# Gate rows loaded third and spread by a product in the warm-up, with new call orders and banks

**Profiler page.** How to read it: one execution, slowest core, us unless ns; L and a number is a source line. 1 busy time by engine, 2 the same in 40 slices (tenths; PEclk the granted TensorE clock), 3 DMA queues, 4 the chain that set the end, 5 groups by cost and what they waited for, 6 DMA issues and landing times.

```text
span 100.1 us, 2183 instructions; the slowest of 8 cores (99.0 to 100.1 us)
## 1 busy us (share of the span) xinstructions
PE 95.2 (95%) x764; PEld 86.5 (86%) x764; DVE 74.9 (75%) x202; ACT 64.7 (65%) x128; POOL 38.5 (39%) x53
## 2 busy tenths in 40 slices
PE   5999799999999999999999999999999999999990
PEld 3769689999999999999796889898968999999980
DVE  0468499468693999999998999999966557167831
ACT  6142899969457948979859798799874002278300
POOL 7120200645519054899964352684042430000000
PEclk9999999999999999999999999999999999999999
DMA  1989999400000000000000000000000000001111
GB/s 45 198 249 307 297 287 278 168 0 0 3 0 7 3 0 0 0 0 7 0 0 0 0 10 0 0 0 3 7 0 0 0 0 0 7 0 52 52 42 63
DMA packets 2720, 5.21 MB, mean 52 GB/s; under 512 B 275, under 2 KB 1427, under 8 KB 2710
## 3 DMA queue, kind: packets, MB, share of 16 engines
q1 hardware_dynamic: 2710, 5.08, 17.5%
HBM read 4.56 MB, written 0.52 MB: 51 GB/s over the span
## 4 chain that ended last, share of the span: by engine, by line
PE 86%; DMA 8%; SPq 2%; issue 1%; ACT 1%; DVE 0%
PE bank L268 56%; DMA stage_ab<-in_wa 8%; PE bank L959 7%; PE bank L909 4%; PE bank L799 4%; PE bank L442 3%; PE bank L544 2%; PE bank L836 2%; PE bank L905 2%; PE bank L784 1%; SPq L992 1%; SPq L988 1%; PE bank L951 1%; ACT hidf L512 1%; PE bank L870 1%
## 5 line engine op out<-in xcount | busy, mean ns | idle before, releaser
L268 PE MATMUL bank<-wb_hi,hid_hi 128*128 128x256 f32 x64 | 18.1, 282 | 0.0
L268 PE MATMUL bank<-wb_lo,hid_hi 128*128 128x256 f32 x64 | 17.9, 280 | 0.0
L268 PE MATMUL bank<-wb_hi,hid_lo 128*128 128x256 f32 x64 | 17.9, 280 | 0.0
L512 ACT ACTIVATE hidf<-bank,stage_ab 128x256 f32<-128x256 f32 x32 | 13.2, 468 | 4.1 <-PE bank L268 2.8
L268 PE MATMUL bank<-xt_hi,wa_hi 128*128 128x256 f32 x64 | 13.3, 289 | 0.7 <-ACT hidf L512 0.7
L629 DVE SCALAR_TENSOR_TENSOR acc<-bank,stage_ab,acc 128x255 f32<-128x255 f32 (+5 forms) x30 | 13.8, 472 | 0.1
L268 PE MATMUL bank<-xt_lo,wa_hi 128*128 128x256 f32 x64 | 12.8, 281 | 0.0
L268 PE MATMUL bank<-xt_hi,wa_lo 128*128 128x256 f32 x64 | 12.7, 279 | 0.0
L525 DVE TENSOR_TENSOR hid_lo<-hidf,hid_hi 128x512 fp32r<-128x512 f32 x14 | 9.6, 686 | 3.5 <-ACT hid_hi L519 3.5
L268 PEld LDWEIGHTS bank<-wb_lo,hid_hi 128*128 128x128 f32 x64 | 12.1, 188 | 0.0
L268 PEld LDWEIGHTS bank<-wb_hi,hid_hi 128*128 128x128 f32 x64 | 12.0, 188 | 0.0
(11 more groups left out here) (131 smaller groups left out, 220.0 us busy)
## 6 DMA issues: line engine op xcount, KB each, us to landing
stage_ab<-in_wb SPq DMA_DIRECT2D x2, 512.0 KB, 7.9
stage_ab<-in_wa SPq DMA_DIRECT2D x3, 256.0 KB, 7.6
stage_io<-in_win SPq DMA_DIRECT2D x1, 640.0 KB, 9.9
X<-in_x SPq DMA_DIRECT2D x2, 256.0 KB, 4.5
stage_io<-in_win SPq DMA_DIRECT2D x2, 256.0 KB, 10.7
stage_io<-in_wout SPq DMA_DIRECT2D x1, 512.0 KB, 11.3
out<-X SPq DMA_DIRECT2D x4, 128.0 KB, 1.7
stage_ab<-in_wa SPq DMA_DIRECT2D x1, 284.5 KB, 4.1
```

The costliest lines, as they stand in the source:

```text
L268: ins = pe.matmul(dst, lhs(a, k), rhs(b, k), start=begin and n == 0, stop=end and n == len(passes) - 1)
L512: ins = a.activation(hidf[n % 2][:, m, :], src[:, m * SEQ:(m + 1) * SEQ], func, bias=prm[:, Q_B0 + 2 * p + m:Q_B0 + 2 * p + m + 1])
```

**Timings so far.**

| what | value |
|---|---|
| median of 3 runs (lowest to highest) | 102.08 us (101.92 to 102.11) |
| span of the profiled execution, slowest core | 100.1 us |
| spans of all 8 cores | 99.0 to 100.1 us |
| TensorE matmuls busy | 95.2 us (95%) |
| VectorE / ScalarE / GpSimd busy | 74.9 / 64.7 / 38.5 us |
| VectorE busy in 40 to 50, 50 to 60, 60 to 70 us | 9.93, 9.66, 9.89 us |
| TensorE's share of the chain that ended last | 86% |
| granted TensorE clock | 1.00 in every stage |

**Reference program.**

```
def ffn(x, Wg, W0a, b0a, W0b, b0b, W1a, b1a, W1b, b1b):
    top = argmax(softmax(x @ Wg.T))              # 2 experts, so the sign of x @ (Wg[0] - Wg[1])
    out0 = gelu(x @ W0a.T + b0a) @ W0b.T + b0b
    out1 = relu(x @ W1a.T + b1a) @ W1b.T + b1b
    return where(top == 0, out0, out1)

def mixer(x):                                    # 8 heads of 64, 16 states
    gate, xBC, dt = split(x @ W_in)
    xBC = silu(causal_conv4(xBC)); dt = softplus(dt + dt_bias); dA = exp(-dt * exp(A_log))
    h = h * dA + dt * x B;  y = h C + D_skip * x  # over 256 steps
    return rmsnorm(y * silu(gate)) * norm_w @ W_out

x = x + 0.5 * ffn(layernorm(x))                  # x: 16 x 256 x 256, float32
x = x + mixer(layernorm(x))
x = x + 0.5 * ffn(layernorm(x))                  # the same weights
```

**Change tried.** The gate rows arrive as two rows of 256 on two partitions, by the third load in the queue. GpSimd writes `sign_rows`, +1 on the first partition and -1 on the second, and one product with two contraction rows both subtracts and spreads; the subtraction on VectorE goes. The product stands ahead of `pe_turn(0)`, and 5 of the 32 warm-up matmuls are dropped. `dve_gate(0)` and `dve_gate(1)` stand earlier, and `act_warm`, a Gelu of one column, stands behind `act_hidden(a, 0, 3)`. The lists of all engines and the banks are in another order throughout; the lists are cut here to their beginnings.

```diff
 PSUM_FILLS = [
-    [("T", 0), ("L1", 0, 1), ("L1", 0, 3), ("BC", 0), ("X", 0, 1), ("PX", 0, 0), ("HP", 0), ("G", 1, 0), ("G", 1, 1),
-     ("T", 4)],
-    [("L1", 0, 0), ("L1", 0, 2), ("L1", 1, 0), ("L2", 0, 1, 1), ("L1", 1, 2), ("DT", 0), ("L2", 1, 0, 1),
-     ("DEC", 0, 1, 0), ("DT", 1), ("PX", 0, 1), ("Y", 0, 1), ("SUM", 1)],
-    [("WG",), ("L2", 0, 0, 1), ("T", 2), ("X", 0, 0), ("X", 1, 1), ("PX", 1, 0), ("CPT", 1), ("Y", 1, 1),
-     ("O", 1, 1), ("L2", 2, 0, 0), ("L1", 3, 3)],
-    [("T", 1), ("L2", 0, 0, 0), ("L2", 1, 0, 0), ("SUM", 0), ("DEC", 0, 0, 1), ("G", 0, 1), ("CPT", 0), ("Y", 0, 0),
-     ("O", 0, 0), ("DEC", 1, 0, 0), ("L1", 2, 1), ("L1", 3, 0), ("L1", 3, 2), ("L2", 3, 1, 0)],
-    [("L1", 1, 1), ("L2", 1, 1, 0), ("G", 0, 0), ("DEC", 0, 1, 1), ("DEC", 1, 0, 1), ("PX", 1, 1), ("T", 5),
-     ("L1", 3, 1)],
-    [("L2", 0, 1, 0), ("L1", 1, 3), ("L2", 1, 1, 1), ("DEC", 0, 0, 0), ("T", 3), ("X", 1, 0), ("MS", 0, 1),
-     ("SB", 1), ("L1", 2, 0), ("HP", 1), ("L1", 2, 3), ("MS", 1, 0), ("MS", 1, 1), ("L2", 2, 1, 1), ("L2", 3, 0, 1)],
-    [("SB", 0), ("BC", 1), ("MS", 0, 0), ("O", 0, 1), ("DEC", 1, 1, 1), ("L1", 2, 2), ("O", 1, 0), ("L2", 2, 0, 1)],
-    [("DEC", 1, 1, 0), ("Y", 1, 0), ("L2", 2, 1, 0), ("L2", 3, 0, 0), ("L2", 3, 1, 1)],
+    [("WG",), ("L1", 0, 0), ("T", 1), ("L1", 1, 1), ("L2", 1, 1, 0), ("DT", 0), ("L2", 1, 0, 1), ("L2", 1, 1, 1),
+     ("SB", 0), ("DEC", 0, 0, 1), ("PX", 0, 0), ("DT", 1), ("O", 0, 1), ("SUM", 1), ("L1", 2, 1), ("CPT", 1),
+     ("L1", 3, 0), ("L1", 3, 2), ("L2", 3, 0, 0)],
+    [("T", 0), ("L1", 0, 1), ("L2", 0, 0, 0), ("L1", 1, 2), ("T", 2), ("X", 0, 0), ("DEC", 0, 1, 0), ("PX", 0, 1),
+     ("HP", 0), ("Y", 0, 1), ("MS", 0, 0), ("SB", 1), ("DEC", 1, 0, 0), ("Y", 1, 0), ("O", 1, 0), ("L2", 2, 1, 1),
+     ("L2", 3, 0, 1)],
+    [("L1", 0, 2), ("L2", 0, 1, 0), ("BC", 0), ("G", 0, 0), ("CPT", 0), ("PX", 1, 0), ("HP", 1), ("Y", 1, 1),
+     ("O", 1, 1), ("L2", 2, 0, 1)],
+    [("L1", 0, 3), ("L2", 0, 0, 1), ("L1", 1, 3), ("SUM", 0), ("DEC", 0, 1, 1), ("Y", 0, 0), ("DEC", 1, 1, 1),
+     ("L1", 2, 2), ("L2", 2, 0, 0), ("L1", 3, 1), ("L1", 3, 3), ("L2", 3, 1, 0)],
+    [("L1", 1, 0), ("L2", 0, 1, 1), ("L2", 1, 0, 0), ("X", 0, 1), ("X", 1, 1), ("T", 4)],
+    [("DEC", 0, 0, 0), ("G", 1, 1), ("G", 1, 0), ("PX", 1, 1), ("T", 5)],
+    [("T", 3), ("BC", 1), ("O", 0, 0), ("DEC", 1, 1, 0), ("L1", 2, 0)],
+    [("G", 0, 1), ("X", 1, 0), ("MS", 0, 1), ("DEC", 1, 0, 1), ("L1", 2, 3), ("MS", 1, 0), ("MS", 1, 1),
+     ("L2", 2, 1, 0), ("L2", 3, 1, 1)],
 ]
...
-        wg_row, wgr = sb("gprod", NEXP * D), sb("wgr", D)
-        gprod = [wg_row[:, t * D:(t + 1) * D] for t in range(TPS)]
-        ones, ones_row = sb("ones", 1), sb("ones_row", P)
+        wg_rows, wgr = sb("gprod", NEXP * D), sb("wgr", D)
+        gprod = [wg_rows[:, t * D:(t + 1) * D] for t in range(TPS)]
+        ones, sign_rows = sb("ones", 1), sb("sign_rows", P)
...
-            g.memset(ones_row[0:1, :], 1.0).then_inc(ones_set, 1)
+            g.affine_select(sign_rows[0:NEXP, :], ones_rows[0:NEXP, :].bitcast(F32), [[0, P]], ALU.is_equal, -1.0, base=0,
+                            channel_multiplier=1).then_inc(signs_set, 1)
...
-        def dve_gate_row(v):
-
-            v.wait_ge(s_wg, 16)
-            v.tensor_tensor(wg_row[0:1, 0:D], wg_row[0:1, 0:D], wg_row[0:1, D:2 * D], ALU.subtract).then_inc(gate_row_set, 1)
-
         def pe_gate_rows(pe):
 
             dst, done = fill(pe, "WG")
-            pe.wait_ge(ones_set, 4)
-            pe.wait_ge(gate_row_set, 1)
-            pe.matmul(dst[:, 0:D], ones_row[0:1, :], wg_row[0:1, 0:D], start=True, stop=True).then_inc(done, 1)
+            pe.wait_ge(signs_set, 1)
+            pe.wait_ge(s_wg, 16)
+            pe.matmul(dst[:, 0:D], sign_rows[0:NEXP, :], wg_rows[0:NEXP, 0:D], start=True, stop=True).then_inc(done, 1)
...
-                a.wait_ge(ones_set, 5)
+                a.wait_ge(ones_set, 4)
...
-            sp.dma_start(wg_row[0:1, :], wg).then_inc(s_wg, 16)
+            sp.dma_start(wg_rows[0:NEXP, 0:D], wg).then_inc(s_wg, 16)
...
             sp_x(sp, 0)
             sp_wa(sp, 0)
+            sp_gate(sp)
             sp_wa(sp, 1)
             sp_x(sp, 1)
             sp_wa(sp, 2)
             sp_wa(sp, 3)
-            sp_gate(sp)
             sp_bias(sp)
...
             for n in range(0, 22):
                 pe_warm(pe, n)
+            pe_gate_rows(pe)
             pe_turn(pe, 0)
-            for n in range(22, 32):
+            for n in range(22, 27):
                 pe_warm(pe, n)
             pe_first(pe, 0, 0)
             pe_first(pe, 0, 1)
             pe_first(pe, 0, 2)
-            pe_gate_rows(pe)
             pe_turn(pe, 1)
             pe_first(pe, 0, 3)
+            pe_first(pe, 1, 0)
             pe_first(pe, 1, 1)
-            pe_first(pe, 1, 0)
             pe_second(pe, 0, 0, 0)
...
-            act_warm(a)
-            act_ident4(a)
             act_wa_hi(a, 0)
+            act_gate_rows(a)
             act_xt_hi(a, 0)
             act_wa_hi(a, 1)
             act_wa_hi(a, 2)
+            act_wa_hi(a, 3)
             act_hidden(a, 0, 0)
-            act_wa_hi(a, 3)
-            act_bias_hi(a)
-            act_hidden_hi(a, 0, 0)
-            act_hidden(a, 0, 1)
-            act_hidden_hi(a, 0, 1)
-            act_xt_hi(a, 1)
             act_wb_hi(a, 0)
             act_wb_hi(a, 1)
+            act_xt_hi(a, 1)
+            act_hidden(a, 0, 1)
+            act_hidden_hi(a, 0, 0)
+            act_bias_hi(a)
+            act_wb_hi(a, 2)
+            act_hidden_hi(a, 0, 1)
+            act_wb_hi(a, 3)
             act_hidden(a, 0, 2)
             act_hidden_hi(a, 0, 2)
-            act_wb_hi(a, 2)
-            act_wb_hi(a, 3)
             act_hidden(a, 0, 3)
+            act_wi_hi(a, 0)
+            act_warm(a)
+            act_hidden_hi(a, 0, 3)
             act_hidden(a, 1, 0)
-            act_hidden_hi(a, 0, 3)
-            act_gate_rows(a)
             act_hidden_hi(a, 1, 0)
+            act_wi_hi(a, 1)
+            act_wi_hi(a, 2)
             act_hidden(a, 1, 1)
-            act_wi_hi(a, 0)
-            act_wi_hi(a, 1)
+            act_clip(a)
             act_hidden_hi(a, 1, 1)
...
             dve_veps(v, 0)
+            dve_clip(v)
             dve_normed(v, 0)
-            dve_clip(v)
             dve_wa_lo(v, 0)
+            dve_gate(v, 0)
             dve_xt_lo(v, 0)
-            dve_wa_lo(v, 1)
             dve_stats(v, 1, 0)
             dve_stats(v, 1, 1)
+            dve_wa_lo(v, 1)
             dve_moments(v, 1)
+            dve_veps(v, 1)
             dve_wa_lo(v, 2)
-            dve_veps(v, 1)
-            dve_gate_row(v)
             dve_normed(v, 1)
             dve_wa_lo(v, 3)
+            dve_gate(v, 1)
+            dve_masks(v, 0)
+            wb_lo(v, 0)
+            dve_xt_lo(v, 1)
+            wb_lo(v, 1)
             hidden_lo(v, 0, 0)
+            dve_bias_lo(v)
             hidden_lo(v, 0, 1)
-            dve_xt_lo(v, 1)
-            dve_bias_lo(v)
-            wb_lo(v, 0)
-            wb_lo(v, 1)
             hidden_lo(v, 0, 2)
-            dve_gate(v, 0)
+            dve_half(v, 0, 1)
             hidden_lo(v, 0, 3)
-            dve_masks(v, 0)
+            dve_half(v, 0, 0)
             hidden_lo(v, 1, 0)
...
-    wg = a["ffn_Wg"].reshape(1, -1)
+    wg = a["ffn_Wg"].reshape(NEXP, D)
...
```

More of the change, by code:

```diff
@@ L246, in macaron @@
         wb_hi_done, wb_lo_done = sem("wb_hi_done"), [sem(f"wb_lo{e}_done") for e in range(NEXP)]
-        ones_set, ones_rows_set, ident_set, gate_row_set, ident4_set, wo_scaled = (sem(n) for n in (
-            "ones_set", "ones_rows_set", "ident_set", "gate_row_set", "ident4_set", "wo_scaled"))
+        ones_set, ones_rows_set, ident_set, signs_set, ident4_set, wo_scaled = (sem(n) for n in (
+            "ones_set", "ones_rows_set", "ident_set", "signs_set", "ident4_set", "wo_scaled"))
         bias_cleared, bias_hi_done, bias_set = (sem(n) for n in ("bias_cleared", "bias_hi_done", "bias_set"))
@@ L1055, in _ @@
             pe_first(pe, 0, 2)
-            pe_gate_rows(pe)
             pe_turn(pe, 1)
             pe_first(pe, 0, 3)
+            pe_first(pe, 1, 0)
             pe_first(pe, 1, 1)
-            pe_first(pe, 1, 0)
             pe_second(pe, 0, 0, 0)
             pe_second(pe, 0, 1, 0)
+            pe_second(pe, 0, 0, 1)
             pe_second(pe, 0, 1, 1)
-            pe_second(pe, 0, 0, 1)
             pe_second(pe, 0, 0, 2)
+            pe_second(pe, 0, 1, 2)
             pe_second(pe, 0, 0, 3)
-            pe_second(pe, 0, 1, 2)
@@ L1068, in _ @@
             pe_second(pe, 0, 1, 3)
+            pe_first(pe, 1, 2)
+            pe_second(pe, 1, 0, 0)
             pe_first(pe, 1, 3)
-            pe_first(pe, 1, 2)
             pe_turn(pe, 2)
-            pe_second(pe, 1, 0, 0)
             pe_second(pe, 1, 1, 0)
+            pe_second(pe, 1, 1, 1)
             pe_bcdt(pe, 0)
-            pe_second(pe, 1, 1, 1)
+            pe_pair(pe, 0, 'X', 0)
             pe_dt(pe, 0)
```

(230 more changed lines are left out.)

4 lines of the change are left out of this document (1 added, 3 removed).

**Forecast.** TensorE was taken to bound the kernel; an early gain of 0.8 us, with half a chance of vanishing through a table load and possible loss behind 40 us, averaged to about 0.4 us: 101.7 us, range 100.8 to 102.7.

**After the run.** Run time went down by 0.79%.

The changed kernel takes 101.42 us (median of 20 runs, 100.97 to 102.04), the kernel before 102.09 us in the same series (101.60 to 103.82). The ratio is 0.9921, 95% interval 0.9897 to 0.9946: faster by 0.8%. Medians and ranges are of all runs; a ratio leaves out the runs in the slower state, in which one die has a lower clock.

What follows compares the result with a forecast made beforehand.

Steps and rivals of the forecast that it cites:

- TensorE bounds the kernel from the first product on, and its pauses are what can be won.: From 7.74 to 97.4 us matmuls run almost without a break and stay the same, so only pauses can be won.
- only TensorE's few pauses and fillers near the start can be won: Near the start: the third product's 0.73 us wait and the gate product's hold from 13.33 to 13.96 us.
- The early part gains 0.8 us, or nothing if the table is loaded again.: Up to the second transposes and next xt_lo: gain 0.8 us, gone if a table load delays the transposes to 14.0 us.
- the gate product in the warm-up: Before the first product: the gate product moves there, and the five removed fillers make room for it.
- the step that waits for `xt_lo`: Product step at 8.37 us, estimated to come 0.4 us later because the first gate reduction stands ahead of the subtraction.
- the third product: First group's third product: an unused bank lets it start at about 11.35 instead of 11.72 us.
- A Copy loads another table and 1.28 us land before the first Gelu.: Before the second transposes: a 1.28 us load delays them to 14.0 us and the gain is gone; half a chance.
- Behind 40 us, where VectorE is 97 to 99% busy, part of the gain may be lost.: Behind 40 us: VectorE is 97 to 99% busy, so part of the gain may be lost; no separate size given.
- The first gate reduction, ahead of `xt_lo`, delays the step that waits for it by 0.4 us.: Near 8.37 us: two tiles at 0.42 us plus 0.08 us reads precede the subtraction; the step comes 0.4 us later.
- 101.7 us, 100.8 to 102.7.: Whole kernel: predicted time and range; faster 0.50, within 0.2% 0.17, slower 0.33.

**Why the prediction was right in its time and wrong in its place.**

**The main cause.** The kernel is 0.8% faster because of the new call lists and banks behind the start. These lists gain only with the gate work done early, out of VectorE's list at 20 to 29 us, where the kernel before has it (20.4 and 28.0 us on core 0). On the mean core TensorE takes 53.95 us from the transposes of norm 3 to its last call in the kernel before and 53.52 us in the changed one. All five kernels with the new later lists took 53.36 to 53.52 us there, whatever their start; all three with the old ones took 53.93 to 53.95 us. Another 0.28 us are won between the first second-layer product and norm 3 (23.88 to 23.60 us). VectorE is rid of the gate reductions in that stretch too. The start itself lost 0.32 us. That leaves 0.39 us on the mean core. No run separates the orders from the banks.

**Neither half wins alone.** With the new start and the old later lists the kernel took 102.14 us, ratio 1.0058 to the kernel before. With the old start and the new later lists, and so the gate work late, it took 103.72 us, ratio 1.0212. In that kernel the first two gate reductions fall beside GpSimd's subtractions and take 1.03 and 1.50 us instead of 0.42. The Trainium skill, page "SBUF — State Buffer", section "SBUF: two separate sides", says that VectorE and GpSimd share a pair of ports, which a VectorE instruction with two SBUF inputs and a GpSimd instruction that reads SBUF can only hold in turn. The trace agrees: both inputs of the reduction (`xn`, `wgr`) are in SBUF, and the second reduction, begun at 19.31 us, ended at 20.81 us, 0.27 us behind GpSimd's subtractions (20.54 us). In the kernel before the same reductions fall into a pause of GpSimd and take 0.43 and 0.42 us (core 0):

```profile
20.41 0.43 DVE L479 SCALAR_TENSOR_TENSOR gprod<-xn,wgr 128x256 f32<-128x256 f32 x1 [2.39 <-ACT wgr L354]
...
20.76 0.42 DVE L479 SCALAR_TENSOR_TENSOR gprod<-xn,wgr 128x256 f32<-128x256 f32 x1
...
23.11 2.02 POOL L330 TENSOR_TENSOR wi_lo<-stage_io,wi_hi 128x256 fp32r<-128x256 f32 x2 [2.68 <-ACT wi_hi L325]
```

But this is only a part of the loss: with ScalarE's copy of the gate rows later still, the one core that kept its full clock had reductions of 0.70 and 0.41 us, and its stretch from the first second-layer product to norm 3 was 25.79 us, against 26.47 us here and 23.60 us in the changed kernel. How the rest divides between the delay of VectorE's list and the new order is open.

**Where the late gain sits.** Added up by kind of call, mean over the cores, behind norm 3:

| calls behind norm 3 | before | changed |
|---|---|---|
| 5 decay transposes | 2.37 | 2.13 |
| 4 `pe_px` transposes | 1.94 | 1.74 |
| 3 `pe_turn` | 1.44 | 1.23 |
| 2 state products | 0.86 | 0.71 |
| 3 `pe_ms` and 3 `pe_out` | 6.05 | 5.83 |
| `pe_out(0, 1)` and `pe_ms(0, 1)` | 1.97 | 2.59 |
| the other 38 (without the last) | 39.33 | 39.27 |

My reading is that the same matmuls take less where a short call no longer meets something unready or unlike at its edge. The kernel before shows two such edges on core 0 (weight loads of TensorE):

```profile
47.98 0.16 PEld L870 LDWEIGHTS bank<-xdt,bw 128*32 128x32 f32 x8 [0.17 <-DVE xdt L843]
48.38 0.20 PEld L909 LDWEIGHTS bank<-M,xdt 128*64 128x64 f32 x4 [0.24 <-ACT cpt L892]
```

They are too short to stand among the matmuls' own waits, since a matmul of 0.28 us starts 0.12 us after the one before and covers up to 0.16 us of waiting. How much of the saving is late data and how much the switch between kinds of matmul, no run here separates. The one row that got longer is a real wait of the changed kernel (slowest core):

```profile
57.84 0.46 POOL L941 TENSOR_TENSOR ssq<-sq 128x128 f32<-128x128 f32 x1
...
58.44 0.35 PE L948 MATMUL bank<-ones,ssq 128*128 128x1 f32 x2 [0.33 <-POOL ssq L941]
```

**Point by point.**

- *TensorE bounds the kernel from the first product on, and its pauses are what can be won.* Right. But the step "only TensorE's few pauses and fillers near the start can be won" failed. The prediction looked for idle rows and held the rest of TensorE's time fixed; 0.71 us came out of that rest.
- *The early part gains 0.8 us, or nothing if the table is loaded again.* On the slowest cores the second transposes came 0.22 us earlier (13.96 to 13.74 us); on the mean core they came 0.35 us later (13.37 to 13.72 us), and the first second-layer product 0.32 us later. Beside the table load (below) the term that was mis-sized is the gate product in the warm-up. It was held to fit into the room of the five fillers taken away, some 0.5 us (ten take 1.01 us from 6.73 to 7.74 us in the kernel before). On the slowest core it starts at 5.99 us and the first transposes only at 6.97 us, 0.98 us later, though the tokens that they read were there at 6.64 us. So the first product started at 8.15 instead of 7.74 us, the step that waits for `xt_lo` came 0.74 us later (8.37 to 9.11 us), not 0.4, and the third product at 11.83 instead of the forecast 11.35 us. On four of the 8 cores the product itself waits for the gate rows to land, as on core 0 (the rows to spread land only then):

```profile
6.66 0.67 PE L347 MATMUL bank<-gprod,sign_rows 2*128 2x256 f32 x2 [0.84 <-DMA gprod<-in_wg]
```

  On the mean core the first transposes came 0.50 us later (6.43 to 6.93 us), and there the gate product is the smaller part, about 0.12 us (0.50 less the 0.38 of the tokens). The tokens themselves came 0.38 us later: half of that is there already when GpSimd's `rstd` ends (5.83 and 6.02 us), and half is `dve_clip`, which now stands ahead of `dve_normed` and waits for the first weight block. On core 1 `rstd` was there at 5.83 us and VectorE wrote the tokens only at 6.78 us:

```profile
6.42 0.17 DVE L694 TENSOR_SCALAR eA<-stage_ab 128x8 f32<-128x8 f32 x1 [1.46 <-DMA stage_ab<-in_wa]
...
6.78 0.73 DVE L427 TENSOR_SCALAR xn<-X,mv,rstd 128x256 f32<-128x256 f32 x2
```

  The forecast had no term for that.
- *A Copy loads another table and 1.28 us land before the first Gelu.* Given half a chance, this happened: a load of 1.28 us at 11.55 us, the second transposes at 13.74 us against 14.0 forecast. With the one-column Gelu put back to the head of the list the kernel took 100.80 us, ratio 0.9863 (the changed kernel 0.9921), and the first second-layer product came 0.49 us earlier on the mean core. The Trainium skill, "ScalarE: Activation LUTs", section "Table sets: the hidden batching unit", says that cheap functions such as copy are in every set and each set has one expensive function; so a Copy could run under any table, and the one loaded for it did not serve the Gelu.
- *Behind 40 us, where VectorE is 97 to 99% busy, part of the gain may be lost.* Wrong in sign. The stage behind norm 3 lost 0.62 us at one place and won 1.05 us over its other calls.
- *The first gate reduction, ahead of `xt_lo`, delays the step that waits for it by 0.4 us.* Failed. In both kernels `xt_lo` starts 0.03 us behind the end of ScalarE's `xt_hi` on every core, so the reductions run in time that VectorE would have waited. The step came 0.53 us later on the mean core (8.59 to 9.12 us) because the transposes came 0.50 us later. The forecast also missed that the reductions leave a place where the new lists can't have them. Put back there, with the gate product and ScalarE's copy of the gate rows late as well, the kernel took 105.65 us, ratio 1.0333, and the step in question still came at 8.94 us, as it did with the gate work early and the Gelu first.
- *101.7 us, 100.8 to 102.7.* Measured 101.42 us. The number held by luck: it averaged an early gain that did not come, and a late gain that it did not have made up for it and for an early loss.

What stays open is the size. The median fell by 0.67 us, the mean core of the profiled executions by 0.39 us. The slowest core doesn't account for the rest: in the 20 runs of the changed kernel it lay 0.52 us above the mean core, in 19 runs of the kernel before, taken beside the experiments and counted in their ratios, 0.54 us. The mean core took 99.20 us there against 99.56 us, 0.36 us less, and the device time 101.45 against 101.83 us in the mean. So the gain may be nearer 0.4% than 0.8%.

One loss of the new start stood in no forecast. On core 2 TensorE waited 1.28 us between the gate product and the first transposes, and its granted clock was 0.50 from 7.4 to 10.7 us. In the 20 runs of the changed kernel 17 of 160 cores have a mean clock under 0.99, in the 19 of the kernel before none of 152; at which place of the run they lost it, only core 2's trace shows. There it cost little, since everything waits for the table load behind it: the second transposes came at 13.86 us, on the mean core at 13.72 us.

**What to carry to other kernels.**

Where TensorE looks 95% busy, compare the time from call to call, not its idle rows: the same transposes took 10 to 15% less with other neighbours. Before work of VectorE is moved, look at what GpSimd does at both places. A tiny use of the first costly function belongs at the head of ScalarE's list: the second table load cost 0.49 us on the mean core, more than the 0.39 us that the whole change brought there. And before a delay is put down to a call that stands ahead in the list, look at what the delayed call waited for last: the gate reductions stood ahead of `xt_lo` and cost it nothing.

**What the runs showed of the hardware that I had not expected.**

- VectorE's reduction of two SBUF tiles of 128x256 took 0.42 us alone and 1.03 and 1.50 us beside GpSimd's subtractions; a low part of 128x512 took 0.69 us and up to 1.76 us. In the kernel in which this happened (old start, new later lists) VectorE was busy for 80.8 us, in the kernel before for 74.9 us.
- A table load started at 0.79 us while the Copy behind it waited for data until 4.54 us, so at the head of the list it costs nothing; the same load at 11.55 us held up the Gelu by its 1.28 us, and the Gelu started 0.02 us behind its end.
- The product with 2 contraction rows and 256 float32 columns took TensorE's list 0.60 us at best, as long as 5 first-layer matmuls with 128 rows at their pace of 0.12 us; in its old place, with 1 row, it took 0.62 us.
- A pause of TensorE in the middle of the kernel can cost clock as well. With the old start, the new later lists and ScalarE's copy of the gate rows behind the fifth hidden product, seven of 8 cores were granted 0.50 (core 0 from 25.7 to 29.0 us) after a pause of 2.1 us, and took some 1.5 us longer to norm 3 than the eighth, which kept 1.00 after a pause of 2.0 us. With the copy moved ahead, and pauses of at most 1.1 us, the clock was 1.00 on all cores there.
